# One decoder layer on one core: batch 0's output chain one step earlier in a hand-written order, and three pieces of side work in other steps

## The chip, the cores and the metric

The kernel runs on one core of a Trainium2 chip. The metric is the device time of one execution in microseconds. The core has five instruction queues that run beside each other and meet at semaphores: TensorE (PE, with weight loads shown as PEld), VectorE (DVE), ScalarE (ACT), GpSimd (POOL) and SyncE (SP).

## What is computed

The input is x (2 batches x 256 rows x 128) and a context (2 x 512 x 128), all float32. The layer has three parts, each followed by a layer norm:

```
x  = layernorm(x + L0_attn(x))                 # top-k rows by a router are replaced by mirrored rows
x1 = x
x2 = layernorm(x1 + softmax(q k^T / sqrt(8)) v Wo + bo)   # 16 heads of width 8, q from x1, k and v from the context
out = layernorm(x2 + shared(x2) + sum over 8 experts of cw[e] * expert_e(x2))   # top 2 by sigmoid router
expert(x) = (silu(x Wg^T) * (x Wu^T)) Wd^T
```

## The kernel before

The work is one list of 58 steps, and each engine walks through it in its own program. `STEPS_ATT` = 32 of them (n = 0 to 31) hold a score block each: `scores(n)` on TensorE writes 128 query rows x 512 keys of two heads to a pair of PSUM banks (`ring`), and VectorE takes the row maxima (L879) of it. A group g of 4 steps serves four heads of one batch; once its maxima are there, GpSimd splits them in two parts (`max_parts`) and TensorE lays them beside the queries (`max_rows(g)`, in step 4g + 5). From then on the transposed scores, already less the maximum, are made per unit u, two heads and half the keys (`scores_t`, in step u + 7; L1063), ScalarE takes exponentials out of their banks (L516), and TensorE multiplies by the values in the step after (`p_v`, L1091; unit pairs, eight steps behind: `PV_LAG`). Matmuls on selections (`k_select_into`, L946 and L947; `q_select_into`, L951 and L952) lay bands of k and q out for each group of heads; these are the side work that `SIDE` assigns to steps ("k1", 1 is band 1 of batch 1; "q1s", 1 makes bands 2 and 3 of q of batch 1). The selections of q wait for `q_lo_ready`, which GpSimd signals (`split_q`, L366 and L367), and scores(4 s) waits until the band s has been copied by ScalarE (L451, L498).

The order of the PSUM banks `e_bank` is a list too: `e_ring()` hands the three banks out in turn to score units, side work, max rows and the chain, and `take_slot` waits until the item three places earlier has been emptied.

When batch 0's last p_v has been done, its chain begins (`CHAIN`): oT transposes the outputs (L1111); VectorE divides by the softmax sums (`divide`, L753 and L760); hT transposes the rows (L1119); VectorE copies to ht with the bias (`copy_ht`, L777); attn is the output projection (L1128), which VectorE adds to x1 and normalizes to x2 with GpSimd's power (L312, L644); x2T transposes x2 (L1139), router makes the logits (L1149). `CHAIN_AT[0]` says in which steps: 31, 32, 33, 35, 37. Batch 1's score units and p_v run beside this until step 40. The first four parts of the experts' up projections (`EARLY_UP`; `up`, L1167) are in steps 36 to 39, six matmuls each; in step 39 the part stands ahead of p_v, in the others behind it. On VectorE `divide(0)` stands behind the last of the 32 reductions. From step 40 (`FIRST_EXPERT`) on each step has 12 matmuls of `up` and 8 of `down` (L1184) for one expert of one batch, and batch 1's chain runs between them.

Every engine takes its instructions in the order of its program; a wait holds up all that is behind it on that engine.

Of the kernel before, what the change touches and what calls it, by code (L numbers as in the profile page):

```python
# [35 lines left out]
E_BANKS = 3  # L36
FIRST_EXPERT = UNITS + PV_LAG

EARLY_UP = {36: (("gate", 0),), 37: (("up", 0),), 38: (("gate", 1),), 39: (("up", 1),)}
STEPS = FIRST_EXPERT + B * FFNS  # L40

LATE = 3
# [2 lines left out]
def max_step(g):  # L45
    return 4 * g + 5


def unit_of(n):

    u = n - 6 if n < 9 else n - 7
    return u if 0 <= u < UNITS and n != 9 else None
# [1 line left out]

SIDE = {0: (("k0", 1),), 1: (("k0", 2),), 2: (("k0", 3), ("k1", 0)), 3: (("q0", 1), ("k1", 1)), 4: (("q0", 2), ("k1", 2)),
        5: (("k1", 3),), 6: (("x1T", 1),), 7: (("q1", 0),), 8: (("q0", 3),), 10: (("q1s", 0),), 14: (("q1s", 1),)}

STATS_1 = 2  # L60

# [1 line left out]


CHAIN = ("oT", "hT", "attn", "x2T", "router")
CHAIN_AT = ((31, 32, 33, 35, 37), tuple(FIRST_EXPERT + f for f in (1, 2, 3, 5, 6)))


def e_ring():

    slots = []
    for n in range(FIRST_EXPERT):
        if unit_of(n) is not None:
            slots += [("half", unit_of(n), 0), ("half", unit_of(n), 1)]
        slots += SIDE.get(n, ())
        slots += [("attn", 0)] if n == CHAIN_AT[0][2] else []
        slots += [("max", g) for g in range(B * SETS) if max_step(g) == n]
        slots += [(kind, 0) for kind, at in zip(CHAIN, CHAIN_AT[0]) if at == n and kind != "attn"]
    return slots
# [13 lines left out]
def decoder_layer(nc, x_rows, x_flip, row_router, ctx_t, wq_bq, wk_bk, wv, wo_wr, bv_bo_br, w_gate, w_up, w_down, out):  # L93
    ctx = ExitStack()
    with ctx:
# [184 lines left out]
        def _(pool):  # L280
# [29 lines left out]
            def power(k, lo, n=TT):  # L310
                pool.wait_ge(var_ready, k + 1)
                return nc.gpsimd.tensor_tensor(rstd[:, lo:lo + n], var_eps[:, lo:lo + n], neg_half[:, 0:n], ALU.pow)  # L312
# [81 lines left out]
            for f in range(B * FFNS):  # L394
                b, e = divmod(f, FFNS)
                if f == CHAIN_AT[1][2] + 1 - FIRST_EXPERT:
                    power(3, TT).then_inc(rstd_ready, 1)
# [14 lines left out]
        def _(act):  # L412
# [62 lines left out]
            def copy_x1t(b):  # L475
                if b == 0:
                    act.wait_ge(x1T_full, 1)
                    nc.scalar.copy(x1t[:, 0, :], x1T_bank[:, 0:T]).then_inc(x1t_ready, 1)
                else:
                    nc.scalar.copy(x1t[:, 1, :], filled(("x1T", 1))[:, 0:T]).then_inc(slot_act, 1)  # L480
# [38 lines left out]
            def copy_o(pair):  # L519

                act.wait_ge(pv_done, 4 * (pair + 1))
                if pair >= 2:

                    act.wait_ge(slot_full, SLOT_OF[("oT", 0)] + 1)
                nc.scalar.copy(o_sb[:, pair % 2, :], o_bank[:, 0:T]).then_inc(o_moved, 1)
# [52 lines left out]
            for n in range(FIRST_EXPERT):  # L578
                if n in (17, 25, 33):
                    copy_o((n - 17) // 8)  # L580
                if unit_of(n) is not None:
                    exps(unit_of(n))
                for item in SIDE.get(n, ()):
                    if item[0] == "x1T":
                        copy_x1t(1)
                    elif item[0] == "q1":
                        copy_q(1)
                    else:
                        empty(item)
                if n == max(V1_AT) + 1:  # L590
                    v_of(1)
                if n == 37:
                    tanh_of(0)
                for g in range(B * SETS):
                    if n == max_step(g):
                        q_max_of(g)
# [3 lines left out]
            for f in range(B * FFNS):  # L600
                n = FIRST_EXPERT + f

                if f and f + 1 < B * FFNS:
                    tanh_of(f + 1)
                if n == CHAIN_AT[1][4] + 2:
                    exp_logits(1)
                if f and f - 1 < B * FFNS - LATE:
                    scale_rows(f - 1)
                if n == CHAIN_AT[1][1] + 1:
                    copy_ht()  # L610
                if n == CHAIN_AT[1][3] + 1:
                    copy_x2t()
# [4 lines left out]
        def _(dve):  # L617
# [132 lines left out]
            def divide(b):  # L750

                src = chain_src("oT", b)[:, :].rearrange("p (t q x) -> p t q x", t=TT, x=32)
                link(nc.vector.reciprocal(inv_den[:, :, :, :], src[:, :, :, 16:32:8].rearrange("p t q a -> p t a q")))  # L753
                if b == 1:

                    dve.wait_ge(slot_full, SLOT_OF[("hT", 0)] + 1)
                for t in range(TT):
                    own = src[:, t, :, 0:16].rearrange("p q (a k) -> p a q k", a=2)
                    inv = inv_den[:, t, :, :].unsqueeze(3).to_broadcast([P, 2, 8, DH])
                    last = nc.vector.tensor_tensor(h_rows[:, t, :].rearrange("p (a q k) -> p a q k", a=2, k=DH), own, inv, ALU.mult)  # L760
                last.then_inc(h_ready, 1)
                dve.wait_ge(h_ready, b + 1)
# [113 lines left out]
            for n in range(STEPS_ATT):  # L876
                g, t, jp = n // 4, n // 2 % 2, n % 2
                dve.wait_ge(scores_full, n + 1)
                nc.vector.tensor_reduce(neg_max[:, g, t, 2 * jp:2 * jp + 2], ring[n % 2][:, :, :], AX.X,  # L879
                                        ALU.max, negate=True).then_inc(maxima, 1)  # L880
                if n == STATS_1:
                    dve.wait_ge(residual_ready, 1)
                    statistics_of(pre_ln, TT)
                    variance_of(TT)
            divide(0)
            dve.wait_ge(ld["bv"], 16)
            copy_ht()
            attn_out(0)
# [8 lines left out]
            for f in range(B * FFNS):  # L897

                n = FIRST_EXPERT + f
# [25 lines left out]
        def _(pe):  # L925
# [227 lines left out]
            def up(part, f):  # L1153
                b, e = divmod(f, FFNS)
                if f == 0 and part == "gate":
                    pe.wait_ge(w_lo, 2 * FFNS)
                    pe.wait_ge(maxima, STEPS_ATT)
                pe.wait_ge(x2t_hi_ready, b + 1)
                hi, lo, dst, full, used = {"gate": (wg_hi, wg_lo, g_bank, g_full, silu_done),
                                           "up": (wu_hi, wu_lo, u_bank, u_full, hidden_ready)}[part]  # L1160
                if f >= 2:
                    pe.wait_ge(used, f - 1)
                for c in range(IC):
                    for k, (w, x) in enumerate(((hi, x2t_hi), (lo, x2t_hi), (hi, x2t_lo))):
                        if k == 2:
                            pe.wait_ge(x2t_split, b + 1)
                        last = nc.tensor.matmul(dst[f % 2][:, T * c:T * c + T], w[:, e, P * c:P * c + P], x[:, b, :],  # L1167
                                                start=(k == 0), stop=(k == 2))
                last.then_inc(full, 1)
# [37 lines left out]
            for n in range(STEPS):  # L1207
                if n == 0:

                    scores(0)  # L1210
                    scores(1)
                elif 1 < n < STEPS_ATT:
                    scores(n)
                if unit_of(n) is not None:
                    scores_t(unit_of(n))
                for item in SIDE.get(n, ()):
                    side(n, item)
                if n in V1_AT:
                    v_proj(1, V1_AT[n])
                if n == CHAIN_AT[0][2]:  # L1220

                    attn_out(0)
                for g in range(B * SETS):
                    if n == max_step(g):
                        max_rows(g)
                if n == FIRST_EXPERT - 1:
                    for part in EARLY_UP[n]:
                        up(*part)
                v = n - PV_LAG
                if 0 <= v < UNITS and v % 2:  # L1230
                    p_v(v // 2, 0)
                if 2 <= v <= UNITS and v % 2 == 0:
                    p_v(v // 2 - 1, 1)
                if n < FIRST_EXPERT:
                    for kind, at in zip(chain, CHAIN_AT[0]):
                        if n == at and kind is not attn_out:
                            kind(0)
                if n in EARLY_UP and n < FIRST_EXPERT - 1:
                    for part in EARLY_UP[n]:
                        up(*part)  # L1240
                if n >= FIRST_EXPERT:
                    f = n - FIRST_EXPERT
                    if f + 2 < B * FFNS:
                        up("gate", f + 2)
                        up("up", f + 2)
                    down(f)
                    for kind, at in zip(chain, CHAIN_AT[1]):
                        if n == at:
                            kind(1)
# [39 lines left out]
```

## Time and profile before

| | |
|---|---|
| median of 3 runs | 119.72 us (119.37 to 119.89) |
| the profiled execution | 119.45 us |
| its span, first to last instruction | 117.7 us |
| TensorE busy | 109.5 us (93%) |
| TensorE weight loads | 82.9 us (70%) |
| VectorE busy | 91.5 us (78%), of which the 32 reductions at L879 38.0 |
| ScalarE busy | 73.4 us (62%), of which the 64 exponentials at L516 34.3 |
| GpSimd busy | 51.2 us (44%) |
| mean granted TensorE clock | 0.986 of full |

The span is what the rows of the trace cover; the execution's own time is 1.75 us longer. Starts of matmuls are measured and their ends are modelled, so durations of neighbours overlap and the distance from start to start is what one costs. The chain of waits merges what follows on one another and cuts overlaps away. The attention steps last from about 13 to 70 us, the experts to about 110.

### The profile page before, as it was taken

The page shows a single profiled execution, that of the slowest core. Times are in us where ns is not written, and L with a number is a line of the kernel's source. Part 1 is how long each engine was busy: PE and PEld are TensorE (multiplying, and loading weights), DVE is VectorE, ACT ScalarE, POOL GpSimd, SP SyncE. Part 2 cuts the span into 40 slices and gives each one's busy share as a digit, 9 for nine tenths or more (in the row PEclk, how much of TensorE's full clock was granted, in tenths as well). Part 3 has the DMA queues.
Part 4 walks back from the last instruction along what each step waited for, and adds up shares of the span by engine and source line. Part 5 has one row for each costly group of instructions (what it writes and reads, how often), then busy time and mean ns, then how long its engine had stood idle before and what let it go on. Part 6 is the DMA issues. An engine that isn't in the chain of part 4 may idle for free.

```text
span 117.7 us, 2649 instructions
## 1 busy us (share of the span) xinstructions
PE 109.5 (93%) x960; PEld 82.9 (70%) x960; DVE 91.5 (78%) x194; ACT 73.4 (62%) x161; POOL 51.2 (44%) x105
## 2 busy tenths in 40 slices
PE   5988899999999999999999999999999999999920
PEld 5945555765565455555555778999999999999910
DVE  6499999788879898898755177776986899956672
ACT  0967587697989898998867645346564435546200
POOL 7852173549997765959111000222542206322211
PEclk9999999999999999999999999999999999999995
DMA  1847799000000000000000000000000000100001
GB/s 34 246 165 251 194 408 398 9 0 0 0 6 6 0 0 6 0 0 6 0 0 0 0 6 0 0 0 0 0 6 0 3 3 6 45 0 0 6 0 45
DMA packets 2877, 5.43 MB, mean 46 GB/s; under 512 B 432, under 2 KB 2224, under 8 KB 2480
## 3 DMA queue, kind: packets, MB, share of 16 engines
q1 hardware_dynamic: 2000, 4.40, 10.8%
q10 hardware_dynamic: 864, 0.85, 2.2%
q8 instruction: 8, 0.13, 0.4%
q14 instruction: 5, 0.04, 0.1%
HBM read 4.99 MB, written 0.26 MB: 45 GB/s over the span
## 4 chain that ended last, share of the span: by engine, by line
PE 79%; DVE 6%; issue 5%; DMA 4%; ACT 2%; POOLq 1%; POOL 1%; DVEq 0%
PE ring L1167 21%; PE o_bank L1091 15%; PE e_bank L1184 11%; PE ring L1029 9%; PE e_bank L1063 8%; DMA x_sb<-x_rows_dram 4%; PE e_bank L946 2%; PE e_bank L1072 2%; PE e_bank L951 2%; DVE junk L680 1%; PE e_bank L947 1%; PE e_bank L1075 1%; PE e_bank L1128 1%; PE e_bank L1111 1%; PE e_bank L1149 1%
## 5 line engine op out<-in xcount | busy, mean ns | idle before, releaser
L879 DVE TENSOR_REDUCE neg_max<-ring 128x2 f32<-128x1024 f32 x32 | 38.0, 1221 | 4.3 <-PE ring L1029 4.1
L516 ACT ACTIVATE probs<-e_bank 128x512 f32<-128x512 f32 x64 | 34.3, 597 | 7.6 <-PE e_bank L1063 7.1
L409 POOL TENSOR_TENSOR x<-x,scaled 128x256 f32<-128x256 f32 x14 | 10.4, 743 | 30.3 <-ACT scaled L560 17.9
L1091 PE MATMUL o_bank<-probs,v_aug 128*32 128x256 f32 x256 | 20.2, 391 | 0.0
L1063 PE MATMUL e_bank<-q_max,k_band 32*128 32x256 f32 x128 | 19.0, 326 | 0.1
L1184 PE MATMUL e_bank<-wd_sb,ctx_sb 128*128 128x128 f32 x140 | 18.3, 274 | 0.0
L1184 PEld LDWEIGHTS e_bank<-wd_sb,ctx_sb 128*128 128x128 f32 x140 | 17.0, 191 | 0.0
L821 DVE SCALAR_TENSOR_TENSOR silu<-tanh_sb,ring 128x512 f32<-128x512 f32 x18 | 12.3, 685 | 4.7 <-ACT tanh_sb L544 4.4
L1029 PE MATMUL ring<-k_band,q_band 32*128 32x512 f32 x64 | 15.5, 493 | 0.3 <-ACT k_band L451 0.2
L829 DVE TENSOR_TENSOR ctx_sb<-ring,silu 128x512 f32<-128x512 f32 x18 | 12.4, 691 | 3.6 <-PE e_bank L1184 3.2
L560 ACT ACTIVATE scaled<-e_bank,weight 128x128 f32<-128x128 f32 x24 | 7.5, 366 | 11.8 <-PE e_bank L1184 11.8
L1063 PEld LDWEIGHTS e_bank<-q_max,k_band 32*128 32x128 f32 x128 | 12.7, 183 | 2.1 <-ACT q_max L507 0.8
L1029 PEld LDWEIGHTS ring<-k_band,q_band 32*128 32x128 f32 x64 | 5.8, 181 | 11.7 <-issue 10.4
L544 ACT ACTIVATE tanh_sb<-ring 128x512 f32<-128x512 f32 x18 | 10.8, 602 | 4.6 <-PE ring L1167 4.1
L1167 PE MATMUL ring<-x2t_hi,wg_hi 128*128 128x256 f32 x36 | 11.6, 323 | 0.0
L1167 PE MATMUL ring<-x2t_hi,wu_hi 128*128 128x256 f32 x36 | 10.2, 283 | 0.0
L1167 PE MATMUL ring<-x2t_hi,wu_lo 128*128 128x256 f32 x36 | 10.1, 279 | 0.0
L1167 PE MATMUL ring<-x2t_lo,wu_hi 128*128 128x256 f32 x36 | 10.0, 279 | 0.0
L1167 PE MATMUL ring<-x2t_hi,wg_lo 128*128 128x256 f32 x36 | 10.0, 279 | 0.0
L1167 PE MATMUL ring<-x2t_lo,wg_hi 128*128 128x256 f32 x36 | 10.0, 279 | 0.0
L312 POOL TENSOR_TENSOR rstd<-var_eps,neg_half 128x2 f32<-128x2 f32 x5 | 3.6, 713 | 14.0 <-DVE var_eps L638 9.3
L1091 PEld LDWEIGHTS o_bank<-probs,v_aug 128*32 128x32 f32 x256 | 5.1, 108 | 4.1 <-ACT probs L516 0.9
(166 smaller groups left out, 198.2 us busy)
## 6 DMA issues: line engine op xcount, KB each, us to landing
wg_sb<-w_gate_dram SPq DMA_DIRECT2D x1, 1152.0 KB, 5.0
wu_sb<-w_up_dram SPq DMA_DIRECT2D x1, 1152.0 KB, 8.3
wd_sb<-w_down_dram SPq DMA_DIRECT2D x1, 1152.0 KB, 10.6
ctx_sb<-ctx_t_dram ACTq DMA_DIRECT2D x2, 256.0 KB, 5.5
flip_sb<-x_flip_dram SPq DMA_DIRECT2D x2, 128.0 KB, 5.2
x_sb<-x_rows_dram ACTq DMA_DIRECT2D x1, 128.0 KB, 4.6
x_sb<-x_rows_dram SPq DMA_DIRECT2D x1, 128.0 KB, 5.2
out_dram<-x SPq DMA_DIRECT2D x1, 128.0 KB, 1.8
```

What stands on the lines that cost most here:

```text
L409: nc.gpsimd.tensor_tensor(x2_b, x2_b, scaled[:, m % 2, :], ALU.add).then_inc(added, 1)
L516: nc.scalar.activation(probs[:, w % 3, 2 * jp + half, :, :], src[:, :].rearrange("p (c t) -> p c t", c=2), ACT.Exp, scale=SCALE).then_inc( ...
L544: nc.scalar.activation(tanh_sb[:, f % 2, :], g_bank[f % 2], ACT.Tanh, scale=0.5).then_inc(tanh_done, 1)
L560: last = nc.scalar.activation(scaled[:, m % 2, D * t:D * t + D], y[:, D * t:D * t + D], ACT.Copy, scale=weight[:, b, t, e - 1:e])
L821: nc.vector.scalar_tensor_tensor(out=silu2[:, f % 2, :], in0=tanh_sb[:, f % 2, :], scalar=1.0, in1=g_bank[f % 2], op0=ALU.add, op1=ALU.mul ...
L829: nc.vector.tensor_tensor(hidden[:, f % 2, :, :].rearrange("p c t -> p (c t)"), u_bank[f % 2], silu2[:, f % 2, :], ALU.mult).then_inc(hidd ...
L879: nc.vector.tensor_reduce(neg_max[:, g, t, 2 * jp:2 * jp + 2], ring[n % 2][:, :, :], AX.X, ALU.max, negate=True).then_inc(maxima, 1)
L1029: last = nc.tensor.matmul(dst[:, jj, :], q_band[band, b, s, P * t:P * t + P], k_band[band, b, s, :], start=True, stop=True, tile_position= ...
L1063: last = nc.tensor.matmul(dst[:, T * cc:T * cc + T], k_band[band, b, s, P * c:P * c + P], q_max[band, g % 2, :], start=True, stop=True, ti ...
L1091: last = nc.tensor.matmul(o_bank[32 * j:32 * j + 32, 0:T], v_aug[:, b, 2 * cp + cc, 4 * I_OF[s] + j, :], probs[:, w % 3, j, cc, :], start= ...
L1167: last = nc.tensor.matmul(dst[f % 2][:, T * c:T * c + T], w[:, e, P * c:P * c + P], x[:, b, :], start=(k == 0), stop=(k == 2))
L1184: last = nc.tensor.matmul(rows_of(f, t), hidden[:, f % 2, c, P * t:P * t + P], wd_sb[:, e, c, :], start=(c == 0), stop=(c == IC - 1))
```

## The change

Batch 0's chain is put one step earlier: `CHAIN_AT[0]` becomes 30, 31, 32, 34, 36, and the early up projections follow (steps 35 to 38, so that all four stand behind p_v, and the special case for step 39 goes away). `tanh_of(0)` moves with them on ScalarE, from step 37 to 36. On VectorE `divide(0)` moves from behind the last reduction (n = 31) to between the reductions of n = 30 and n = 31. In `SIDE`, q0 band 1 moves from step 3 to 2, k1 band 1 from step 3 to 4 (ahead of what stands there), and the second q1s from step 14 to 13. The order of the banks follows from the lists. No operation is added or removed.

```diff
-EARLY_UP = {36: (("gate", 0),), 37: (("up", 0),), 38: (("gate", 1),), 39: (("up", 1),)}
+EARLY_UP = {35: (("gate", 0),), 36: (("up", 0),), 37: (("gate", 1),), 38: (("up", 1),)}
...
-SIDE = {0: (("k0", 1),), 1: (("k0", 2),), 2: (("k0", 3), ("k1", 0)), 3: (("q0", 1), ("k1", 1)), 4: (("q0", 2), ("k1", 2)),
-        5: (("k1", 3),), 6: (("x1T", 1),), 7: (("q1", 0),), 8: (("q0", 3),), 10: (("q1s", 0),), 14: (("q1s", 1),)}
+SIDE = {0: (("k0", 1),), 1: (("k0", 2),), 2: (("k0", 3), ("k1", 0), ("q0", 1)), 4: (("k1", 1), ("q0", 2), ("k1", 2)),
+        5: (("k1", 3),), 6: (("x1T", 1),), 7: (("q1", 0),), 8: (("q0", 3),), 10: (("q1s", 0),), 13: (("q1s", 1),)}
...
-CHAIN_AT = ((31, 32, 33, 35, 37), tuple(FIRST_EXPERT + f for f in (1, 2, 3, 5, 6)))
+CHAIN_AT = ((30, 31, 32, 34, 36), tuple(FIRST_EXPERT + f for f in (1, 2, 3, 5, 6)))
...
-                if n == 37:
+                if n == 36:
                     tanh_of(0)
...
                                         ALU.max, negate=True).then_inc(maxima, 1)
+                if n == CHAIN_AT[0][0]:
+                    divide(0)
                 if n == STATS_1:
...
-            divide(0)
             dve.wait_ge(ld["bv"], 16)
...
-                if n == FIRST_EXPERT - 1:
-                    for part in EARLY_UP[n]:
-                        up(*part)
...
-                if n in EARLY_UP and n < FIRST_EXPERT - 1:
+                if n in EARLY_UP:
                     for part in EARLY_UP[n]:
                         up(*part)
```

## Rows read from the trace of the kernel before

**Rows 1.** The page, its chain of waits by engine.

```profile
PE 79%; DVE 6%; issue 5%; DMA 4%; ACT 2%; POOLq 1%; POOL 1%; DVEq 0%
```

**Rows 2.** Table by stage: stretch, length, busy (count) per engine, clock, DMA.

```profile
54.00:71.40 17.40, 17.20 (x177) 10.61 (x173) 10.33 (x29) 11.45 (x24) 2.95 (x7) 1.00 0.01 2
71.40:108.00 36.60, 36.60 (x321) 36.49 (x317) 28.92 (x66) 18.39 (x45) 11.05 (x15) 1.00 0.02 5
```

**Rows 3.** Timeline, steps 2 to 4: start, length, engine, line, operation, count.

```profile
16.25 0.74 POOL L367 TENSOR_TENSOR q_lo<-q_sb,q_hi 128x256 fp32r<-128x256 f32 x1
...
16.39 1.27 ACT L451 ACTIVATE k_band<-e_bank,one_rows 128x512 fp32r<-128x512 f32 x2 [0.31 <-PE e_bank L947]
16.42 0.40 PE L947 MATMUL e_bank<-k_lo,sel_lo 128*128 128x512 f32 x1
...
16.75 0.50 PE L1029 MATMUL ring<-k_band,q_band 32*128 32x512 f32 x2
...
17.18 0.39 PE L951 MATMUL e_bank<-q_hi,sel_q_hi 128*128 128x256 f32 x1
...
17.52 0.39 PE L946 MATMUL e_bank<-k_hi,sel_k_hi 128*128 128x512 f32 x1
...
17.72 0.37 ACT L498 CAST q_band<-e_bank 128x256 fp32r<-128x256 f32 x1
17.75 0.40 PE L947 MATMUL e_bank<-k_lo,sel_lo 128*128 128x512 f32 x1
...
18.19 3.48 DVE L879 TENSOR_REDUCE neg_max<-ring 128x2 f32<-128x1024 f32 x3
...
18.23 0.50 PE L1029 MATMUL ring<-k_band,q_band 32*128 32x512 f32 x2
```

**Rows 4.** Timeline of TensorE, step 14: the second q1s and the p_v behind it.

```profile
33.75 0.39 PE L951 MATMUL e_bank<-q_hi,sel_q_hi 128*128 128x256 f32 x1
...
34.42 0.64 PE L1091 MATMUL o_bank<-probs,v_aug 128*32 128x256 f32 x8
```

**Rows 5.** Timeline of VectorE, steps 30 to 35.

```profile
54.54 2.48 DVE L879 TENSOR_REDUCE neg_max<-ring 128x2 f32<-128x1024 f32 x2 [0.30 <-PE ring L1029]
56.99 0.36 DVE L753 RECIPROCAL inv_den<-e_bank 128x32 f32<-128x32 f32 x1
57.38 0.49 DVE L760 TENSOR_TENSOR h_rows<-e_bank,inv_den 128x128 f32<-128x128 f32 x2
...
62.23 0.60 DVE L644 TENSOR_SCALAR x<-pre_ln,moments,rstd 128x128 f32<-128x128 f32 x2 [0.84 <-POOL rstd L312]
```

**Rows 6.** The chain that ended last, steps 31 to 39: start, length, what.

```profile
55.32 0.32 PE ring L1029
...
56.36 0.58 PE e_bank L1111 x4
56.95 0.58 PE e_bank L1063 x3
...
58.10 0.38 PE e_bank L1119 x2
...
58.61 0.49 DVE ht L777
...
59.24 0.68 PE e_bank L1128 x4
...
61.79 0.61 PE e_bank L1063 x3
...
64.66 0.91 PE ring L1167 x6
65.57 0.43 PE e_bank L1063 x4
...
68.93 1.56 PE ring L1167 x12
```

**Rows 7.** Table by stage behind the last matmul, columns as in rows 2.

```profile
113.00:114.30 1.30, 0.00 (x0) 0.00 (x0) 1.20 (x6) 0.00 (x0) 0.00 (x0) 1.00 0.00 0
```

## Prediction

> **What bounds the kernel now.** I read the page's chain of waits first [rows 1]: 79% of the span is TensorE, so time is lost or won where TensorE waits or carries more. The table by stage [rows 2] says the same of the two late stretches: TensorE is busy for 17.20 of 17.40 us while batch 0 goes from the last scores to its first experts (54.0 to 71.4), and for all of the 36.60 us of the experts (71.4 to 108). Matmul ends are modelled, so a busy TensorE may still wait; a wait shows as a distance from one start to the next that is longer than the work. The reader is to look at starts. In steps 2 to 4 [rows 3] they follow each other tightly: it is TensorE that is late there, and a delay before step 4 goes on through the stretches behind it.
>
> The work of the last attention steps is fixed: a transposed score unit (scores_t) takes 0.43 us, as at 65.57 [rows 6]. What can change is what TensorE waits for. Three waits stand in the old order. Behind the row transposition (L1119, at 58.10 for 0.38) comes one scores_t (0.43), up to 58.91; L1128, the output projection, starts at 59.24: 0.33 us of waiting for ht. The scores_t at 56.95 takes 0.58 instead of 0.43 (0.15), and the one at 61.79 takes 0.61 (0.18), both for the exponentials that empty their banks [rows 6].
>
> **Part A, batch 0's chain one step sooner, the division between reductions 30 and 31.** No operation is added or removed; order changes.
> TensorE: the output transposition (0.58 us [rows 6]) leaves step 31 and comes behind step 30, ahead of scores(31). Old scores(31) starts at 55.32, and with its scores_t and a p_v fills the 1.04 us up to the transposition at 56.36. The transposition now runs 55.32 to 55.90, then come those 1.04 us, and the row transposition starts at 56.94, 1.16 us sooner than at 58.10; with its 0.38 it ends at 57.32.
> VectorE: reduction 30 is the first of the two that start at 54.54 and last 2.48 together [rows 5], so it ends at 55.78. The division waits for the transposition and starts 0.05 after its landing, as it does now (56.94 to 56.99), so at 55.95. It runs from 56.99 to 57.87 today, 0.88 us [rows 5], so to 56.83: in time for the row transposition. But reduction 31 is next on the queue, 1.24 us, to 58.09. The copy to ht (L777), which could start at about 57.45, stands behind it: 58.13, plus 0.49, 58.62. The projection follows 0.14 later (59.10 to 59.24 today), at 58.76 [rows 6].
> TensorE has, after 57.32, one scores_t (0.43), to 57.75, and then nothing that it may do before the projection, as its queue is in order: p_v(11,1) and all of step 33 stand behind it. The wait is 58.76 - 57.75 = 1.01 us against 0.33: **+0.68 us**. Put otherwise, the chain is moved by 1.04 us of transposition start and arrives 0.48 sooner at the projection, while TensorE gets there 1.16 sooner. Reduction 31 itself, 1.07 later, harms nothing: its readers (the last max_parts, then max_rows(7) in step 33) come some 2 us behind it.
> Next: x2 ends at 62.83 today (62.23 plus 0.60 [rows 5]), 3.59 behind the projection's start, so at 62.35; TensorE, with two scores_t, two p_v, the max rows and a fill-in between, reaches the x2 transposition at about 62.6. It doesn't wait. Because the transposition of x2 and then the early experts now part the score units, the 0.18 wait should go, and the 0.15 one falls within the wait for ht: **-0.33 us**.
> The early experts: four parts of six matmuls. Old order: two stand alone (0.91 us each, as at 64.66) and two run together at 68.93 (1.56). The new order has all four alone, each between a p_v and a scores_t or p_v: 2 x 0.91 - 1.56 = **+0.26 us** [rows 6], the price of two more changes between narrow and full-width matmuls.
> Sum of part A: 0.68 - 0.33 + 0.26 = **+0.61 us**. Bounds: -0.2 if the projection hardly waits; +0.9 if no wait goes and the router's work is late as well. On that: exp_logits stands on ScalarE behind the last exponentials, which now come about 1.2 us later, and routing then ends near 73.3, just ahead of silu(1); expert 3's gate part waits for silu(1) with about 0.25 us to spare. I cost it at nothing.
>
> **Part B1, q0 band 1 into step 2, k1 band 1 into step 4.** The order of the banks stays; only scores(3) and scores(4) shift against them. In step 2 the k1 selection's second matmul starts at 16.42 and takes 0.23 [rows 3], so TensorE is free at 16.65. The q selection needs q_lo, which GpSimd ends at 16.99 (16.25 plus 0.74). Today scores(3) fills that time (16.75), and the q selection starts at 17.18. In the new order the selection waits to 17.05, and scores(3) waits behind it: 17.05 plus 0.34 (17.18 to 17.52) plus 0.10 for the change of width (0.33 from 16.42 to 16.75 less 0.23) gives 17.49, and it takes 0.43: 17.92. Scores(4) needs the copied band: ScalarE has k copies until 17.66 (16.39 plus 1.27) and so starts this copy at 17.67 at the soonest, against 17.72 today; scores(4) comes at 18.18 instead of 18.23. At that point k1 band 1 has been done in the old order and still stands ahead in the new one, two matmuls of 0.23 (17.52 to 17.75): 0.46 - 0.05 = **+0.41 us**. VectorE is not touched by scores(3): reduction 3 starts at 18.19, behind the statistics [rows 3], and scores(3) lands by 18.0. Bounds: 0, if a later wait takes it up; +0.5, if scores(4) isn't sooner at all.
>
> **Part B2, the second q1s from step 14 to step 13.** Its four matmuls take 0.67 us as a group of their own (33.75 to 34.42 [rows 4]); beside the max rows, which have the same width, one change (0.10) goes. On the other side step 14's exponentials now come later and p_v(3,0) needs them. I take **-0.05 us**, between -0.2 (both changes and the max rows' own wait go) and +0.15 (scores(14), now behind 0.57 us more, idles VectorE).
>
> **Sum:** 0.61 + 0.41 - 0.05 = +0.97 us. The profiled execution took 119.45 us for a span of 117.7, 0.27 under the median of 119.72. So 120.42 on the one base, 120.69 on the other; I take 120.6.
>
> **The clock.** The longest new wait is 1.01 us without a matmul. From 113 to 114.3 us TensorE did nothing, and its granted clock was 1.00 to the end of it, the level of 2.4 GHz [rows 7]. The Trainium skill (TensorE: Matmul & The Clock Gate, Part 1) says that the low level is the default and only activity keeps the high one. By the rows the wait costs itself and no more; were the clock to fall in it, the 2 us of TensorE work behind it would take up to 2 us more, and that is the last rival.
>
> **Rivals.**
> 1. *The lead pays (not slower).* The mechanism is the place of reduction 31: if VectorE is through with it when the row transposition lands, the projection starts near 58.0, TensorE waits some 0.3 us as today, and A is about -0.1 (-0.33 + 0.26). It decides at the point where division plus reduction 31 end before 57.4; my sum has 58.09. With B1's delay taken up too, the kernel gains 0.1 to 0.2: 119.6; with B1 whole, 120.0. For it: the transposition's wait for its bank is long over. Against it: a queue in order and a 1.24 us reduction of which nothing can be cut.
> 2. *B1 costs nothing.* Steps 5 to 13 hold a wait that doesn't move (a GpSimd one), so only A counts: +0.56, 120.2. Against it: I find each wait there to depend on TensorE's own earlier work.
> 3. *A true gain*: the narrower bank distances free the attention loop, and B2 gives more than 0.2; with rival 1 this reaches -0.7: 119.0.
> 4. *More than forecast*: the clock falls, or expert 3 waits for silu(1): 121.5 and over.
>
> **How the numbers follow.** Forecast (A and B1 as summed) 0.50; rival 2 0.18, rival 1 0.17, rival 3 0.07, rival 4 0.08. The range 119.5 to 121.3 leaves out rival 3 and most of rival 4; its upper end is the sum of the upper bounds, 119.72 + 0.9 + 0.5 + 0.15. A difference under 0.5% (0.6 us) can't be told from none with this kernel. The forecast lies 0.3 us above that limit, so a tenth of it falls within; so do rival 1 and most of rival 2. Faster 0.08, same 0.34, slower 0.58.
>
> **What would show it.** The division's two instructions at about 55.9 plus the early slip, ahead of one reduction alone; ht right behind that reduction; the projection over 1 us behind the row transposition's end; four groups of six early-expert matmuls at 0.9 each. In step 2, the q selection waiting for GpSimd's q_lo, and k1 band 1 behind scores(4). I am wrong if ht starts without VectorE having been busy until then, or if the scores of steps 6 to 10 start where they did.

## The result, and the profile after

The changed kernel takes 120.62 us (median of 5 runs, 120.46 to 120.74) against 119.72: ratio 1.008 with a 95% interval of 1.005 to 1.0111. The forecast was 120.6. Later runs of the kernel before, beside the experiments, have medians of 119.59, 119.53 and 119.48 us, so against those the difference would be 1.0 to 1.1 us; the changed kernel itself was not run beside them. Medians here count every execution, also the few that ran over 1% slower at a lower granted clock (0.92 to 0.985), while ratios and their intervals leave those out; the two differ by up to 0.2 us.

| | before | after |
|---|---|---|
| profiled execution | 119.45 us | 120.64 us |
| span | 117.7 us | 118.9 us |
| TensorE busy | 109.5 us | 109.8 us |
| VectorE busy | 91.5 us | 91.6 us |
| mean granted clock | 0.986 | 0.992 |

The work is the same and the chain of waits of the page is TensorE's still, with 2 points less TensorE, one more VectorE and one more "issue" than in [rows 1]:

```profile
PE 77%; DVE 7%; issue 6%; DMA 4%; ACT 2%; POOLq 1%; POOL 1%; DVEq 0%
```

The table by stage, cut at the scores of step 30 and where step 40, the first of the experts, begins, against [rows 2]:

```profile
54.40:72.60 18.20, 17.64 (x177) 10.81 (x173) 9.68 (x27) 11.45 (x24) 2.94 (x6) 1.00 0.01 2
```

The 17.40 us of this stretch became 18.20, with 0.56 us in which not even a modelled end covers the idleness (0.20 before); its clock stayed at 1.00, the level of 2.4 GHz, through the new wait, as [rows 7] had let me expect.

Steps 2 to 4 in the timeline of TensorE, with GpSimd's q_lo, against [rows 3]. This execution began its attention steps 0.09 us sooner (first scores at 13.29 instead of 13.38), so 0.09 is to be added when starts are compared:

```profile
16.16 0.74 POOL L367 TENSOR_TENSOR q_lo<-q_sb,q_hi 128x256 fp32r<-128x256 f32 x1
...
16.34 0.39 PE L948 MATMUL e_bank<-k_lo,sel_lo 128*128 128x512 f32 x1
...
17.05 0.36 PE L952 MATMUL e_bank<-q_hi,sel_q_hi 128*128 128x256 f32 x1 [0.32 <-ACT k_band L451]
...
17.45 1.12 PE L1030 MATMUL ring<-k_band,q_band 32*128 32x512 f32 x4
...
18.51 0.50 PE L947 MATMUL e_bank<-k_hi,sel_k_hi 128*128 128x512 f32 x1
...
20.08 0.50 PE L1030 MATMUL ring<-k_band,q_band 32*128 32x512 f32 x2
```

The q selection waits behind the k selection of 16.34. Its releaser is inferred as ScalarE, whose first copy from 16.30 ends near 16.99; but the selection's bank needs only the copy before that one (15.31 plus 0.68, 15.99), so what it waits for is GpSimd's q_lo (16.16 plus 0.74, 16.90). Then come scores(3) and scores(4) with no other work between them, one group of four; inside it scores(4) waits for the copied band and loads its weights at 18.05. K1 band 1 comes at 18.51, which lay ahead of scores(4) before. Scores(5) start at 20.08, 6.79 us behind the first scores instead of 6.41 (19.79 less 13.38): 0.38 late.

VectorE, steps 30 to 32, against [rows 5]:

```profile
54.94 1.23 DVE L879 TENSOR_REDUCE neg_max<-ring 128x2 f32<-128x1024 f32 x1 [0.32 <-PE ring L1030]
56.33 0.36 DVE L753 RECIPROCAL inv_den<-e_bank 128x32 f32<-128x32 f32 x1 [0.16 <-PE e_bank L1112]
56.72 0.49 DVE L760 TENSOR_TENSOR h_rows<-e_bank,inv_den 128x128 f32<-128x128 f32 x2
57.24 1.23 DVE L879 TENSOR_REDUCE neg_max<-ring 128x2 f32<-128x1024 f32 x1
58.38 0.48 DVE L777 TENSOR_SCALAR ht<-e_bank,bv_sb 128x256 f32<-128x256 f32 x1
```

The copy to ht has no idle time before it: it stands right behind reduction 31. The chain that ended last, the same steps, against [rows 6]:

```profile
55.70 0.60 PE e_bank L1112 x4
56.33 0.37 DVE inv_den L753
...
57.24 0.59 DVE neg_max L879
57.94 0.45 issue
58.38 0.49 DVE ht L777
58.87 0.14 issue
59.01 0.68 PE e_bank L1129 x4
59.69 0.57 PE o_bank L1092 x8
...
61.75 0.67 PE e_bank L1064 x4
...
68.87 0.90 PE ring L1168 x6
...
70.77 0.91 PE ring L1168 x6
71.68 1.00 PE o_bank L1092 x16
72.68 1.61 PE ring L1168 x12
```

Behind the output transposition, up to the projection, the chain leaves TensorE and runs over VectorE, which it did only for the copy to ht before. A score unit takes 0.67 us at 61.75 where 0.43 is its work. The early experts of steps 37 and 38 are two groups of 0.90 and 0.91.

### The profile page after: what moved, and what is told of

It is laid out like the page before. It is cut to its first block, busy times and chain, and to the rows that moved or that the text cites. A ratio compares the mean times of both kernels' runs of the same rounds, so it can differ in the third digit from the quotient of the medians.

```text
span 118.9 us, 2650 instructions
## 1 busy us (share of the span) xinstructions
PE 109.8 (92%) x960; PEld 82.7 (70%) x960; DVE 91.6 (77%) x194; ACT 73.3 (62%) x161; POOL 51.3 (43%) x105
## 4 chain that ended last, share of the span: by engine, by line
PE 77%; DVE 7%; issue 6%; DMA 4%; ACT 2%; POOLq 1%; POOL 1%; DVEq 0%
PE ring L1168 21%; PE o_bank L1092 15%; PE e_bank L1185 11%; PE ring L1030 8%; PE e_bank L1064 7%; DMA x_sb<-x_rows_dram 4%; PE e_bank L1073 2%; PE e_bank L947 2%; DVE junk L680 1%; PE e_bank L952 1%; PE e_bank L948 1%; ACT k_band L451 1%; PE e_bank L1076 1%; PE e_bank L1129 1%; PE e_bank L1112 1%
```

## The experiments

One figure of each trace is compared throughout: the distance from the first scores to step 40, where the experts begin, as the chain has it (its row starts 0.06 or 0.07 us behind the first matmul of that step in every trace, as the chain cuts the overlap away). Before it is 71.49 - 13.38 = 58.11 us. Each kernel has one trace. The distance is free of what a run loses at its start; the times are medians, beside those of the kernel before from the same series of runs.

| kernel | distance | against before | median | before |
|---|---|---|---|---|
| the change | 59.39 | +1.28 | 120.62 | 119.72 |
| a_chain | 58.95 | +0.84 | 120.28 | 119.59 |
| b1_side | 58.47 | +0.36 | 119.93 | 119.59 |
| b2_q1s | 58.28 | +0.17 | 119.66 | 119.59 |
| c_attn33 | 58.31 | +0.20 | 119.73 | 119.59 |
| a_short31 | 58.45 | +0.34 | 119.82 | 119.53 |
| short31_only | 58.17 | +0.06 | 119.53 | 119.48 |
| a_old_ups | 59.15 | +1.04 | 120.62 | 119.53 |
| b1_q_only | 58.46 | +0.35 | 119.85 | 119.53 |
| b1_k_only | 58.55 | +0.44 | 119.83 | 119.53 |
| b2_step12 | 58.17 | +0.06 | 119.52 | 119.48 |
| d_max_first | 58.20 | +0.09 | 119.60 | 119.48 |
| d_no_fill | 58.21 | +0.10 | 119.52 | 119.48 |

**Part A alone** (a_chain): the lines of `CHAIN_AT`, `EARLY_UP`, `tanh_of(0)` and `divide(0)`, with the old `SIDE`.

```diff
-CHAIN_AT = ((31, 32, 33, 35, 37), ...
+CHAIN_AT = ((30, 31, 32, 34, 36), ...
...
+                if n == CHAIN_AT[0][0]:
+                    divide(0)
```

> Part A alone: the chain and the early up projections a step sooner, the division between reductions 30 and 31, side work as before. Theory of the prediction (the projection waits for ht behind reduction 31): 0.6 to 0.8 us slower than before; TensorE idles 0.9 to 1.1 us between the scores of unit 25 and the projection, against 0.3 to 0.4. Rival (the chain's lead pays and the time of the whole change came from the side work): within 0.2 us of before.

+0.69 us, ratio 1.007 (1.0044 to 1.0095). TensorE's timeline, from the row transposition to the max rows:

```profile
57.00 0.41 PE L1120 MATMUL e_bank<-ident,h_rows 128*128 128x128 f32 x2
57.34 0.81 PE L1064 MATMUL e_bank<-q_max,k_band 32*128 32x256 f32 x4
58.65 0.68 PE L1129 MATMUL e_bank<-wor_sb,ht 128*128 128x128 f32 x4 [0.50 <-DVE ht L777]
59.27 0.64 PE L1092 MATMUL o_bank<-probs,v_aug 128*32 128x256 f32 x8
59.84 0.50 PE L1064 MATMUL e_bank<-q_max,k_band 32*128 32x256 f32 x4
60.27 0.39 PE L1073 MATMUL e_bank<-q_band,ident_r 128*128 128x256 f32 x1
```

The score unit's start and the projection's lie 1.31 us apart, of which 0.43 is the unit: 0.88 us of waiting, against 0.41 before by the same reading (58.40 to 59.24). The first rival falls: the lead does not pay.

**Part B1 alone** (b1_side), `SIDE` with the new steps 2 to 4 and the old 14.

```diff
-2: (("k0", 3), ("k1", 0)), 3: (("q0", 1), ("k1", 1)), 4: (("q0", 2), ("k1", 2)),
+2: (("k0", 3), ("k1", 0), ("q0", 1)), 4: (("k1", 1), ("q0", 2), ("k1", 2)),
```

> Part B1 alone: q0 band 1 into step 2, k1 band 1 into step 4. Theory: 0.3 to 0.4 us slower, all of it there by scores(5), 20.1 instead of 19.8, and kept to the end. Rival (a later wait that does not move takes it up): within 0.1 us of before, the starts of the scores meeting those of before again by step 15.

+0.34 us; the runs scatter and by themselves don't tell it from none (ratio 1.0014, 0.9973 to 1.0054), but the trace carries the 0.38 of scores(5) in full to the experts (+0.36). The starts of the reductions stay 0.35 to 0.37 late from step 9 on: nothing later takes it up, and rival 2 falls by the trace.

**Part B2 alone** (b2_q1s).

```diff
-10: (("q1s", 0),), 14: (("q1s", 1),)}
+10: (("q1s", 0),), 13: (("q1s", 1),)}
```

> Part B2 alone: the second q1s in step 13 instead of 14. The prediction took -0.05 us. From the trace of the changed kernel I now expect +0.1 to +0.2: step 14's exponentials start later, ScalarE idles before them and has no slack to win that back in the steps behind. Rival (the saved change of matmul width counts): 0.1 to 0.2 faster.

+0.07 us in time (ratio 1.0021, 0.9998 to 1.0043), +0.17 in the trace. VectorE's timeline, reductions 14 to 17, first in the kernel before and then here:

```profile
33.84 1.23 DVE L879 TENSOR_REDUCE neg_max<-ring 128x2 f32<-128x1024 f32 x1 [0.50 <-PE ring L1029]
35.53 3.52 DVE L879 TENSOR_REDUCE neg_max<-ring 128x2 f32<-128x1024 f32 x3 [0.47 <-PE ring L1029]
```

```profile
34.50 4.65 DVE L879 TENSOR_REDUCE neg_max<-ring 128x2 f32<-128x1024 f32 x4 [1.09 <-PE ring L1029]
```

and ScalarE's, the exponentials from step 14 on:

```profile
34.54 3.38 ACT L516 ACTIVATE probs<-e_bank 128x512 f32<-128x512 f32 x6 [0.45 <-PE e_bank L1063]
```

VectorE idles 1.09 us ahead of reduction 14, but 0.50 and 0.47 of idle time stood there before, so that is 0.12 more. ScalarE idles 0.45 ahead of that step's exponentials and then runs for 3.38 us without a gap; the score unit of step 15 takes 0.71 us beside it (34.97 to 35.68) where it took 0.45. By the starts of the reductions the delay is 0.59 us at step 14, 0.05 in steps 15 to 17 and 0.10 to 0.17 from step 18 on. That ScalarE, with no time to spare, is what keeps it is argued from these rows, not shown by a run of its own.

**The second q1s in step 12** (b2_step12), where no max rows stand.

```diff
-14: (("q1s", 1),)}
+12: (("q1s", 1),)}
```

> The second q1s in step 12, where no max rows stand, instead of 14 (or of 13, as in the change). Theory (the price of step 13 is that it stacks q1s and the max rows, so that step 14's scores and exponentials start late and ScalarE idles): no such price here, within 0.1 us of before, by the starts of the scores of step 18. Rival (the price comes from having q1s early at all, by the order of the banks): 0.15 us slower, as in step 13.

The same as before (ratio 0.9992, 0.997 to 1.0015); +0.06 in the trace, and 0.05 to 0.07 at every reduction from step 15 on. By one trace each, standing in one step with the max rows costs 0.1 us more than merely being early; the times don't separate the two.

**Only q0 band 1, only k1 band 1** (b1_q_only, b1_k_only).

```diff
-2: (("k0", 3), ("k1", 0)), 3: (("q0", 1), ("k1", 1)),
+2: (("k0", 3), ("k1", 0), ("q0", 1)), 3: (("k1", 1),),
```

> Only q0 band 1 moved, from step 3 to 2; k1 band 1 stays in step 3. By the steps of the prediction: the selection waits for q_lo to 17.05, scores(3) at 17.5, k1 band 1 behind it to 18.4, scores(4) at 18.45 instead of 18.23: 0.2 us slower, by the starts of scores(5) and of the later scores too. Rival (the wait for q_lo is the whole of B1's price): 0.4 us later.

```diff
-3: (("q0", 1), ("k1", 1)), 4: (("q0", 2), ("k1", 2)),
+3: (("q0", 1),), 4: (("k1", 1), ("q0", 2), ("k1", 2)),
```

> Only k1 band 1 moved, from step 3 to 4. By the steps of the prediction: no wait for q_lo, but TensorE idles between the q selection's end (17.6) and scores(4), which waits for ScalarE's copy of q band 1 (18.1), and k1 band 1 (0.46 us) comes behind it: 0.35 to 0.4 us slower, as much as B1 whole, by the start of scores(5). Rival (the wait for q_lo is B1's price): the same as before.

+0.32 us (ratio 1.0026, 1.0003 to 1.0049) and +0.30 (1.0032, 0.9999 to 1.0064); traces +0.35 and +0.44. Within the noise of the times and 0.1 us of the traces, either half costs as much as the whole. The q half in TensorE's timeline:

```profile
17.04 0.36 PE L951 MATMUL e_bank<-q_hi,sel_q_hi 128*128 128x256 f32 x1 [0.31 <-ACT k_band L451]
...
17.44 0.50 PE L1029 MATMUL ring<-k_band,q_band 32*128 32x512 f32 x2
17.87 0.50 PE L946 MATMUL e_bank<-k_hi,sel_k_hi 128*128 128x512 f32 x1
...
18.52 0.50 PE L1029 MATMUL ring<-k_band,q_band 32*128 32x512 f32 x2
```

The k half:

```profile
17.27 0.28 PE L952 MATMUL e_bank<-q_lo,sel_lo 128*128 128x256 f32 x1
18.11 0.50 PE L1029 MATMUL ring<-k_band,q_band 32*128 32x512 f32 x2 [0.55 <-ACT q_band L498]
```

With q alone moved I had expected 0.2 and it is 0.35: a selection of its own between two score blocks takes 0.65 us (17.87 to 18.52) and not the 0.46 of its two matmuls, since it pays for a change of width on either side. With k alone moved there is no wait for q_lo, but TensorE stands still until q band 1 is copied (to 18.11), and k1 band 1 comes behind that. With both moved, the wait for q_lo and the one for the copy share the stretch ahead of scores(4), so they don't add.

**Part A with a short reduction 31** (a_short31). It reads 64 keys of 512 in that one step.

```diff
-ring[n % 2][:, :, :], AX.X,
+ring[n % 2][:, :, 0:S if n < STEPS_ATT - 1 else 64], AX.X,
```

> Part A alone, and the reduction of n = 31 reads only the first 64 of its 512 keys, so that it takes about 0.3 us instead of 1.22 (the maxima of one score block are those of fewer keys). Theory (reduction 31 ahead of ht is the price of part A): ht starts when the row transposition has landed, about 57.5 instead of 58.03, the projection near 58.1 instead of 58.65, and the run is 0.4 to 0.6 us faster than part A alone (120.28), about 119.8. Rival (the projection waits for something else, or ScalarE's exponentials bind the stretch): under 0.2 us faster than part A alone.

0.46 us faster than part A alone by the two medians, 0.40 when each is taken against the kernel before in its own series; the traces say 0.50. VectorE:

```profile
56.78 0.29 DVE L879 TENSOR_REDUCE neg_max<-ring 128x2 f32<-128x128 f32 x1
57.42 0.48 DVE L777 TENSOR_SCALAR ht<-e_bank,bv_sb 128x256 f32<-128x256 f32 x1 [0.34 <-PE e_bank L1120]
```

Now ht waits for the row transposition, and TensorE's wait for the projection is 0.39 us (57.23 to 58.05, less the unit) and not 0.88. **The same short reduction in the kernel before** (short31_only):

> Control: the kernel before with the short reduction of n = 31 (it reads 64 of its 512 keys), nothing else. The division waits there for the output transposition, which lands 0.1 us before the whole reduction ends, so a shorter one gives under 0.1 us: the same as before. If instead it gives as much as it gave to part A (0.46 us), the reduction's own length and not its place ahead of ht is what part A pays for.

The same as before (ratio 0.9993, 0.9971 to 1.0015). So it is the reduction's place ahead of ht that part A pays for, 0.40 to 0.50 us; 0.3 of part A is something else.

**Part A with the early experts in their old steps** (a_old_ups), `EARLY_UP` and `tanh_of(0)` as before.

```diff
-EARLY_UP = {35: (("gate", 0),), 36: (("up", 0),), 37: (("gate", 1),), 38: (("up", 1),)}
+EARLY_UP = {36: (("gate", 0),), 37: (("up", 0),), 38: (("gate", 1),), 39: (("up", 1),)}
```

> Part A's chain and division, but the early up projections and the first tanh in their old steps 36 to 39 (the last one ahead of p_v again). Theory: 0.2 to 0.3 us faster than part A alone, since the third and fourth part run together again (1.56 us instead of 2 x 0.91). Rival (the early experts' place costs nothing, the score units had to wait for ScalarE anyway): the same as part A alone.

A miss: 120.62 us, slower than part A alone by 0.34 (0.20 by the traces). The chain that ended last:

```profile
64.16 0.34 DVE x2t L786
64.50 0.04 issue
64.55 0.50 PE e_bank L1064 x4
...
69.89 1.61 PE ring L1168 x12
```

The pair does run together (1.61 instead of 1.81). But without an expert part behind the x2 transposition the score unit of step 36 gets to its bank before VectorE's third copy of x2 has emptied it (64.55, 0.38 us behind where the p_v before it leaves off, 63.60 plus 0.57), and what is won at the end is lost here and more. Moving the early experts along was right for part A.

**Only the two transpositions a step sooner** (c_attn33), with the division between reductions 30 and 31 as in part A; projection and the rest as before.

```diff
-CHAIN_AT = ((31, 32, 33, 35, 37), ...
+CHAIN_AT = ((30, 31, 33, 35, 37), ...
```

> Only oT and hT a step sooner (30, 31), with the division between reductions 30 and 31; projection, x2, router and early up projections in their old steps (33, 35, 37), side work as before. By the theory ht is ready at about 58.6 and TensorE, which has a p_v and two score units before the projection, gets there at 58.75: the wait for ht of 0.33 us is gone and nothing takes its place: 0.2 to 0.4 us faster than before, about 119.4. Rival (reduction 31's later end costs by itself, or the stretch is bound by ScalarE's exponentials): no faster than before.

The rival was right: no gain (ratio 1.0009, 0.9992 to 1.0027). The chain that ended last:

```profile
58.58 0.49 PE e_bank L1064 x4
59.07 0.04 issue
59.11 0.61 ACT probs L516
59.72 0.04 issue
59.76 0.39 PE e_bank L1073
```

The projection starts without a wait, but the max rows behind it wait for the bank that ScalarE's exponentials of unit 26 give back at 59.72. The output transposition stands ahead of unit 24 now, and ScalarE idled 0.82 us for that (0.23 before). ScalarE is nearly as late as TensorE here; a wait taken from one is found at the other.

**Max rows first, and without the fill-in** (d_max_first, d_no_fill). In step 33 `max_rows(7)` and its copy go ahead of unit 26; the second kernel also lacks the fill-in.

```diff
+                if n == max_step(B * SETS - 1):
+                    max_rows(B * SETS - 1)
                 if unit_of(n) is not None:
                     scores_t(unit_of(n))
...
-                if b == 0:
-                    keep_busy(dst, 1)
```

> The kernel before with one thing changed: in step 33 max_rows(7) and its copy on ScalarE stand ahead of the scores of unit 26, in the order of the banks too. TensorE then has 0.47 us more to do while it waits for ht, and that work is gone behind the projection: the old wait of 0.33 to 0.41 us should shrink to 0.1, and the kernel be 0.2 to 0.3 us faster than before. Rival (ScalarE's exponentials of unit 26, now 0.5 us later, bind instead, as they did where only the transpositions were a step sooner): within 0.1 us of before.

> As the one with max_rows(7) first, and without the fill-in matmul ahead of the x2 transposition (0.33 us at 62.95 in the trace of before; its result is overwritten). If x2 is ready by the time TensorE gets there this gives up to 0.3 us more; x2 comes 3.6 us behind the projection, and by my sum TensorE gets there 0.1 to 0.2 us before it: 0.1 to 0.3 us faster than with the fill-in, 0.3 to 0.5 faster than before. Rival (the place is bound by the chain of x2 or by ScalarE): no gain over the version with the fill-in.

Neither gains: ratios 1.0 (0.9979 to 1.0021) and 0.9995 (0.997 to 1.002). The chain of the first, and of the second:

```profile
59.13 0.89 PE e_bank L1066 x4
60.02 0.64 PE e_bank L1131 x4
```

```profile
62.58 0.61 DVE x L647 x2
63.19 0.14 issue
63.33 0.41 PE e_bank L1140 x2
```

I had overlooked a bank: by the new order the second half of unit 26 takes the one that the row transposition used, and that is free only once ht is copied. So the wait moved into the unit (0.89 instead of 0.43) and the projection, behind it, came later still. Without the fill-in the x2 transposition waits for x2 itself, ready at 63.19. No version tried beats the kernel before. One order was not tried: part A with the copy to ht ahead of reduction 31.

## Why the prediction was right

**The wait for ht behind reduction 31** happened as described: shown by part A alone, and priced by a_short31 with its control. I had ht at 58.13 and the projection at 58.76; in a_chain they are at 58.03 and 58.65. The wait on TensorE is 0.88 us and not 1.01, mostly because ht began 0.10 sooner than summed. The row transposition itself waits 0.12 for the division, which I had called in time (p_v at 56.31 and the transposition at 57.00 in a_chain, 0.69 apart instead of 0.57). The 58.09 for the end of reduction 31 is a slip: 56.83 and 1.24 make 58.07.

**Part A's size**: +0.61 forecast, +0.69 timed, +0.84 by the trace. What failed is the term of -0.33, and two costs were missing. By the starts of the matmuls the waits of the kernel before are 0.15, 0.41 and 0.24 us; I had read 0.15, 0.33 and 0.18 in the chain, which cuts overlaps away. The 0.15 fell into the wait for ht, and the last one went from its unit, but a wait of 0.24 stands one unit earlier in its place (61.75 in the trace of the change). ScalarE in a_chain:

```profile
59.97 0.37 ACT L525 COPY o_sb<-o_bank 128x256 f32<-128x256 f32 x1 [1.01 <-PE o_bank L1092]
60.43 1.09 ACT L516 ACTIVATE probs<-e_bank 128x512 f32<-128x512 f32 x2
```

The second half of unit 27 takes the bank of the second half of unit 26, whose exponentials end at 61.52, and unit 27 now follows unit 26 after 1.48 us (59.84 to 61.32) instead of 2.32, as the projection no longer stands between them. The copy of the outputs ahead of them adds 0.05 us at most: they start 0.59 us behind their unit, and 0.54 where no copy stands ahead (57.34 to 57.88). So the waits are 0.88 and 0.24, together 0.32 more than before, where I had 0.68 - 0.33 = 0.35: that this sum came out is luck, as most of its readings were off. The missing costs are the 0.12 at the row transposition and a change of width: the projection is no longer followed by the max rows of the same width, and takes 0.62 us up to the p_v (58.65 to 59.27) instead of 0.44 up to the max rows (59.24 to 59.68). With about 0.22 for the early experts, 0.32 + 0.12 + 0.18 + 0.22 gives the 0.84 of the trace. The +0.26 for the early experts measured 0.20 to 0.25 (0.90 + 0.91 against 1.56 and 1.61), though undoing it costs more.

**Part B1**: +0.41 forecast, +0.34 timed, +0.36 by the trace and +0.38 at scores(5). With the 0.09 added, the q selection started at 17.14 (summed: 17.05) and scores(4) loaded its weights at 18.14 (18.18). That either half alone costs the whole I had not seen; I had left out the price of a second change of width.

**Part B2**: -0.05 forecast, +0.07 timed, +0.17 by the trace. This step missed its sign, just past its bound of +0.15 in the trace. I had named the idle VectorE and the late exponentials and put them below a saved change of width. The change was saved (q1s and max rows take 1.23 us together, 32.16 to 33.39, instead of 0.67 and 0.66), the late start cost more.

**The rest**: the clock did not fall in a wait of 0.88 us; the high level that the Trainium skill (TensorE: Matmul & The Clock Gate, Part 1) ascribes to activity outlasted it. Routing ended at 73.85 and not near 73.3, and silu(1) came right behind it on VectorE (its row starts at 73.76, the two overlap), as feared; expert 3's gate part still started straight behind the down projection, at 74.94, with silu(1) done at 74.44. With the two misses (A too small, B2 of the wrong sign) the trace has 1.28 us where I summed 0.97; the timed difference is 0.90, as the first runs of before were 0.1 to 0.2 us slower than the later ones. That 120.6 was met to 0.02 us is luck; the main wait and part B1 are not.

## What to carry to other kernels

Moving one link of a chain forward helps only if each engine on it is free at the new time: look at what stands between two links on the engine that serves both, here a 1.2 us reduction between the division and the copy. Before work is swapped to fill a wait, write down who frees the bank that each moved item takes; four of my attempts failed on that (a_old_ups, c_attn33, d_max_first, d_no_fill), with ScalarE hardly less late than TensorE. And count a change between narrow and full-width matmuls for each place where work is put alone.

## What I had not expected of the hardware

A change between the 32-row or 32-column matmuls and the 128x128 ones costs 0.1 to 0.2 us each time on TensorE, and a piece of work put alone pays it on both sides: two 512-column matmuls take 0.46 us among their like (0.23 each) and 0.65 alone between two score blocks, and the projection takes 0.62 us ahead of a p_v and 0.44 ahead of the max rows. Two such places are the size of many differences measured here.
